# A two-layer hypergraph and edge-network kernel on one core: dense row statistics once per pair of octets, nine small VectorE operations per octet in place of seventeen, four x buffers

## Chip, core and metric

The kernel runs on one core of a Trainium2 chip. The metric is the device time of one execution in microseconds (us). In what follows PE is TensorE, DVE is VectorE, ACT is ScalarE, POOL is GpSimd, and SP is the engine that here only issues DMAs.

## What is computed

There are 100,000 nodes with 128 features and 25,000 edges sorted by destination. The two layers in short:

```python
gathered = x[src];  scores = gathered @ W0[0]
w = softmax of scores within each destination
x = layernorm(x + segment_sum(w * gathered, dst))              # first norm
bf  = ssp(ssp(exp(-128 (edge_weight - mu)**2) @ W1 + b1) @ W2 + b2)
msg = x[src] * edge_attr * bf * cutoff(edge_weight)
x = layernorm(x + ssp(segment_prod(msg, dst) @ W3 + b3))       # second norm
```

`ssp(v)` is softplus(v) - ln 2. Nodes without an edge get a product of ones, so their second layer adds one constant row, the same for all of them.

## The kernel before

**Three stretches.** 100,000 rows make 98 octets of 1,024 rows (8 tiles of 128 rows); 25,000 edges make 49 quads of 512. Stretch A1 has steps 0 to 48: step i normalizes octet i twice as if it had no edge (the dense part), and for quad i works out where each source row will be found, and its score. Between A1 and A2 stands a short serial softmax over chunks. Stretch A2 has steps 49 to 99: the other 49 octets, and for one quad per step the weighted running sum, a gather of the destination rows and a store to `node_rows`. Stretch B goes over the 49 quads again (second layer) and scatters the finished rows; it begins when all of A2 is stored.

**The dense part.** SP loads octet i into `xo` (two buffers). DVE takes row statistics (`dense_stats`, eight bn_stats), and `stats_part` makes the variance V and more from them with seven operations on 128x8. ACT `first_rstd` makes 1/deviation and the deviation. DVE `split_stats` splits four numbers per row into three bf16 parts with five operations on 128x32; PE `transpose_stats` transposes them and ACT `copy_stats` copies them out of PSUM. PE `fill` puts the octet into two PSUM banks by a float32 product with the identity, then adds the constant row; ACT `square_sums` squares and sums it (eight operations with an accumulator read each); PE `add_terms` adds mean and edge terms. DVE `second_variance` and `second_scale` make the second scale with five operations, between them ACT `second_rstd`. ACT `dense_out` scales the octet into `oo` (two buffers) and SP stores it.

**What sets the order.** Every engine runs its own program of steps, written out by hand, and waits on semaphores that count. In step i ACT does `dense_out(i-2)` first half, `first_rstd(i)`, `dense_out(i-2)` second half, `second_rstd(i-1)`, `square_sums(i)`, `copy_stats(i)`. PE does `fill(i)` (each half waits for ACT to have left the bank), `add_terms(i-1)`, `transpose_stats(i)` and the edge work. DVE does `second_variance(i-1)`, `split_stats(i)`, `second_scale(i-1)`, `dense_stats(i+1)` and `stats_part(i+1)`, with edge work placed between dependent small operations: in A1 `compare_sources`, four `use_found` and four `scores`, in A2 `weigh`, `node_sums` and `running_sum` (a scan). `Chain.settle` makes DVE wait for its own last result. SP loads octet i+1 in step i, when octet i-1 has been read by `dense_stats` and by `fill`.

Of the kernel before, what the change touches and what calls it, by code (L numbers as in the profile page):

```python
# [4 lines left out]
P = 128  # L5
OCT = 8
# [34 lines left out]

def straight(start, stop, body):


    for i in range(start, stop):
        body(i, i % 2, i // 2)


def back(i, slot, half, k):

    return i - k, (slot - k) % 2, half + (slot - k) // 2

# [26 lines left out]
def gnn_kernel(nc, x, src_tiles, dst_tiles, next_tiles, weight_tiles, src_flat, dst_flat, weight_flat, attr,  # L79
# [20 lines left out]
    with ctx:  # L100
# [84 lines left out]
        def take2(*free, **kw):  # L185
# [3 lines left out]
        xo, oo = take2(OCT, F), take2(OCT, F)  # L189
        st = take2(OCT, 6)  # L190
        (df, v2, dd, V, q1, q2, t1, t2, t3, t4, lnv, rstd, lnv2, rstd2, scale, qsum) = (
            take2(OCT) for _ in range(16))
        stats = take2(4, OCT)
        rest1, rest2 = take2(4 * OCT), take2(4 * OCT)
        parts = take2(P // 2, dt=BF16)
        statsT = take2(P // 2, dt=BF16)
        srcrow = take2(QE, dt=I32)
# [40 lines left out]
        x_in, o_stored = sem2("x_in"), sem2("o_stored")  # L238
# [41 lines left out]
        VAR_OPS, V_AT = 7, 6  # L280
        VAR2_OPS, VAR2_AT, SCALE_AT = 5, 4, 5
        SPLIT_OPS = 5
# [6 lines left out]
        A1 = (0, 4, 4 + (NQ - 4) // 2 * 2, NQ)  # L289
        a2lo = NQ + 4 + NQ % 2  # L290
        A2 = (NQ, a2lo, max(a2lo, NO - 2), NO + 2)
# [7 lines left out]
        def _(sp):  # L299
            def load_dense(i, slot, half):  # L300
                wait_past(sp, bn_done, i - 1)
                wait_past(sp, d_filled[1], i - 1)
# [4 lines left out]
                sp.dma_start(xo[slot], rows_).then_inc(x_in[slot], 16)  # L307

            load_dense(0, 0, 0)
            sp.dma_start(src_i[:, :], src_tiles).then_inc(idx_in, 16)  # L310
# [27 lines left out]
            def ahead(i, slot, half):  # L338
                return i + 1, 1 - slot, half + slot
# [7 lines left out]
            def step_a1(i, slot, half):  # L347
                n, s, h = ahead(i, slot, half)
                if live(n, NQ):
                    load_sources(n, s, h)  # L350
                load_dense(n, s, h)
                k, s, h = back(i, slot, half, 2)
                if live(k, NO):
                    store_dense(k, s, h)

            def step_a2(i, slot, half):
                n, s, h = ahead(i, slot, half)
# [994 lines left out]
```

## Time and profile before

| what | value |
|---|---|
| median of 3 runs | 1242.13 us (1241.67 to 1243.03) |
| the profiled execution's own time | 1246.01 us |
| its span, first to last instruction | 1244.2 us |
| DVE busy | 1153.1 us, 93% |
| ACT busy | 1021.3 us, 82% |
| POOL / PE busy | 804.1 us / 729.9 us |
| mean granted TensorE clock | 0.826 of full |

Busy time of an engine is the time in which at least one of its instructions runs; instructions of one engine overlap, so what one costs is read from start to start. A mean over the span mixes the three stretches.

### The profile page before, as it was taken

The numbers are of one execution on the slowest core, as the hardware profiler recorded it, in microseconds if no ns is written. First come the engines' busy times: TensorE is split into PE (matmuls) and PEld (weight loads), VectorE is DVE, ScalarE is ACT, GpSimd is POOL, SyncE is SP. The second block draws the span as 40 slices with busy tenths as digits, with TensorE's granted clock in tenths as the row PEclk, the third lists the DMA queues.
The fourth block names the chain that finished last, engine by engine and source line by source line (L and its number), as shares of the span: only waits on it lengthen the run. The fifth ranks groups of instructions, "written<-read, shape, count | busy, mean of one in ns | idle before, by whom it ended". The sixth has DMA issues, their size and how long they took to land.

```text
span 1244.2 us, 23033 instructions
## 1 busy us (share of the span) xinstructions
PE 729.9 (59%) x2883; PEld 369.8 (30%) x2913; DVE 1153.1 (93%) x5654; ACT 1021.3 (82%) x3977; POOL 804.1 (65%) x788
## 2 busy tenths in 40 slices
PE   0676677667646666677674355555555565655551
PEld 0333333333323333333332133323223232322320
DVE  6999999999979999999985699999999999999993
ACT  1788888989748889888886588889898888889883
POOL 6777767770006666666665767777777777777634
PEclk9999999999969999998988667676676867677685
DMA  4688888886538888988887333444444433344420
GB/s 138 192 261 254 257 255 261 255 264 219 181 113 284 288 285 302 289 286 277 294 272 237 111 102 107 118 123 125 127 127 123 126 118 120 122 128 129 129 82 30
DMA packets 162495, 233.59 MB, mean 188 GB/s; under 512 B 22551, under 2 KB 102942, under 8 KB 162422
## 3 DMA queue, kind: packets, MB, share of 16 engines
q1 hardware_dynamic: 137334, 194.15, 48.4%
q0 software_dynamic: 25088, 38.81, 11.7%
q14 instruction: 69, 0.57, 0.1%
q8 instruction: 4, 0.07, 0.0%
HBM read 168.40 MB, written 77.09 MB: 197 GB/s over the span
## 4 chain that ended last, share of the span: by engine, by line
POOL 28%; DVE 24%; issue 18%; DMA 15%; ACT 7%; PE 6%; SPq 2%; DVEq 0%; ACTq 0%; POOLq 0%
POOL out_dram L473 16%; DMA work<-in_x 14%; POOL gathered L434 12%; DVE work L506 7%; ACT work L1070 4%; PE bank L1197 4%; DVE work L796 3%; DVE junk L706 2%; DVE junk L694 1%; ACT ajunk L1047 1%; DVE work L684 1%; PE bank L1198 1%; DVE work L525 0%; SPq L336 0%; DVE work L642 0%
## 5 line engine op out<-in xcount | busy, mean ns | idle before, releaser
L434 POOL DMA_INDIRECT work<-in_x,xd_idx x196 | 196.3, 1002 | 206.6 <-DVE work L810 158.3
L1197 PE MATMUL bank<-work,ident 128*128 128x512 f32 x392 | 241.2, 700 | 117.4 <-ACT work L1070 103.8
L434 POOL DMA_INDIRECT gathered<-node_rows,row_idx x196 | 212.9, 1086 | 67.2 <-issue 67.2
L473 POOL DMA_INDIRECT out_dram<-work,out_idx x196 | 194.5, 992 | 89.5 <-issue 57.3
L434 POOL DMA_INDIRECT gathered<-in_x,src_i x196 | 200.1, 1021 | 68.4 <-issue 61.7
L1047 ACT ACTIVATE ajunk<-bank 128x128 f32<-128x128 f32 x784 | 204.9, 289 | 31.9 <-PE bank L1198 16.2
L1293 PE MATMUL bank<-work,w2s 128*128 128x512 f32 x98 | 100.8, 1132 | 215.5 <-DVE work L965 215.5
L1070 ACT ACTIVATE work<-bank,work 128x128 f32<-128x128 f32 x784 | 224.7, 383 | 2.2 <-issue 0.6
L506 DVE BATCH_NORM_STATS2 work<-work 128x6 f32<-128x128 f32 x784 | 169.5, 278 | 20.4 <-DMA work<-in_x 19.3
L1047 ACT ACTIVATION_READ_ACCUMULATOR ajunk<-bank 128x1 f32 x784 | 172.4, 220 | 0.0
L1197 PEld LDWEIGHTS bank<-work,ident 128*128 128x128 f32 x392 | 65.7, 206 | 195.0 <-ACT work L1070 134.5
L1113 ACT ACTIVATE work<-work,ones 128x512 f32<-128x512 f32 x147 | 105.8, 720 | 1.7
L1297 PE MATMUL bank<-work,w1s 128*128 128x512 f32 x98 | 91.7, 1039 | 17.9 <-ACT work L1162 17.9
L1111 ACT ACTIVATE work<-work 128x512 f32<-128x512 f32 x147 | 91.6, 623 | 1.7
L1293 PEld LDWEIGHTS bank<-work,w2s 128*128 128x128 f32 x98 | 24.1, 306 | 228.4 <-DVE work L965 129.0
L1304 PEld LDWEIGHTS bank<-w3s,work 128*128 128x128 f32 x392 | 73.0, 259 | 34.8 <-issue 31.3
L1169 ACT ACTIVATE work<-work 128x128 f32<-128x128 f32 x196 | 80.1, 479 | 1.8 <-DVE work L1000 1.8
L1278 PE MATMUL bank<-ident,work 128*128 128x128 f32 x196 | 34.0, 299 | 75.3 <-DVE work L796 75.2
L1198 PE MATMUL bank<-c,ones_bf 128*128 128x512 bf16 x169 | 70.1, 415 | 0.0
L1304 PE MATMUL bank<-w3s,work 128*128 128x128 f32 x392 | 68.7, 334 | 0.5 <-issue 0.4
L954 DVE BATCH_NORM_STATS2 work<-gathered 128x6 f32<-128x128 f32 x196 | 53.9, 275 | 13.8 <-DMA gathered<-node_rows,row_idx 13.8
L694 DVE SCALAR_TENSOR_TENSOR junk<-bank,src_code,iota 128x128 f32<-128x128 f32 x196 | 66.3, 339 | 0.0
(208 smaller groups left out, 2047.0 us busy)
## 6 DMA issues: line engine op xcount, KB each, us to landing
work<-in_x SPq DMA_DIRECT2D x98, 512.0 KB
out_dram<-work SPq DMA_DIRECT2D x97, 512.0 KB
work<-in_src_flat SPq DMA_DIRECT2D x49, 256.0 KB, 5.4
work<-decay_flat SPq DMA_DIRECT2D x49, 256.0 KB
node_rows<-work SPq DMA_DIRECT2D x49, 256.0 KB
work<-in_weight_flat SPq DMA_DIRECT2D x49, 256.0 KB, 4.0
work<-cont_flat SPq DMA_DIRECT2D x49, 256.0 KB, 3.9
work<-in_attr SPq DMA_DIRECT2D x48, 256.0 KB, 2.8
```

The costliest lines, as they stand in the source:

```text
L434: nc.gpsimd.indirect_dma_start(dst, None, table, bass.IndirectOffsetOnAxis(ap=idx[:, t:t + 1], axis=0), bounds_check=bound, oob_is_err=Fal ...
L473: nc.gpsimd.indirect_dma_start(out, bass.IndirectOffsetOnAxis(ap=out_idx[:, t:t + 1], axis=0), o[s][:, j, :], None, bounds_check=last_node ...
L506: ins = v.bn_stats(st[s][:, j, :], xo[s][:, j, :])
L1047: qs_c.add(a(ajunk[:, j % 2, :], D[s][j // QUAD][:, (j % QUAD) * P:(j % QUAD + 1) * P], ACT.Square, accum_out=qsum[s][:, j:j + 1]))
L1070: ins = a(oo[s][:, j, :], D[s][b][:, (j % QUAD) * P:(j % QUAD + 1) * P], ACT.Copy, scale=scale[s][:, j:j + 1])
L1111: chain.add(a(l, l, ACT.Exp, scale=-1.0))
L1113: chain.add(a(l, l, ACT.Ln, bias=one))
L1197: mm(D[s][b][:, :], ident[:, :], xo[s][:, QUAD * b:QUAD * (b + 1), :], start=True, stop=False)
L1198: mm(D[s][b][:, :], ones_bf[:, :], c3[:, :, :], start=False, stop=True).then_inc(d_filled[b], 1)
L1293: mm(Z2[qs][:, :], w2[:, :], h1, start=True, stop=True).then_inc(z2_done, 1)
L1297: mm(Z1[s][:, :], w1[:, :], e0, start=True, stop=True).then_inc(z1_done, 1)
L1304: ins = mm(Z3[qs][:, j * P:(j + 1) * P], prod[qs][:, j * P:(j + 1) * P], w3[:, :], start=False, stop=(j == QUAD - 1))
```

## The change

The row statistics' combination, `first_rstd`, the split, the transposes and `copy_stats` are done once for a pair of octets p, with operands twice as wide; `stats_part` makes one addition of two kinds at once and one squaring of two kinds (5 operations per pair). `split_stats` has two more operations, which prepare `u`, so that `second_variance` and `second_scale` have three per octet instead of five. That makes 5 + 7 + 2x3 = 18 per pair. There are four `xo` buffers, `dense_stats` works two octets ahead and SP loads three ahead. The small edge operations that stood between parts of a split now stand alone in odd steps. The comparison of sources and its load take 98 partitions instead of 128.

```diff
-        xo, oo = take2(OCT, F), take2(OCT, F)
+        xo, oo = [take(OCT, F) for _ in range(4)], take2(OCT, F)
-            def load_dense(i, slot, half):
-                wait_past(sp, bn_done, i - 1)
-                wait_past(sp, d_filled[1], i - 1)
+            def load_dense(i, k, r):
+                wait_past(sp, bn_done, i - 3)
+                wait_past(sp, d_filled[1], i - 3)
...
             load_dense(0, 0, 0)
+            load_dense(1, 1, 0)
...
-                sp.dma_start(srcrow[slot], src_flat[bass.ds(i * QE, QE)].partition_broadcast(P)
+                sp.dma_start(srcrow[slot], src_flat[bass.ds(i * QE, QE)].partition_broadcast(H)
...
-            def stats_part(i, s, between):
-
+            def stats_part(p, between):
+
+                s = p % 2
+                pieces = st[s].rearrange("p (o j) c -> p o j c", o=2)
+                df, v2 = stats[s][:, :, 4, :], stats[s][:, :, 5, :]
                 between(0)
-                dve.wait_ge(bn_done, i + 1)
-                var.begin(i)
-                twice_mean = stats[s][:, 3, :]
-                var.add(v.tensor_tensor(twice_mean, st[s][:, :, 1], st[s][:, :, 4], ALU.add))
-                var.add(v.tensor_tensor(df[s], st[s][:, :, 1], st[s][:, :, 4], ALU.subtract))
-                var.add(v.tensor_tensor(v2[s], st[s][:, :, 2], st[s][:, :, 5], ALU.add))
+                dve.wait_ge(bn_done, 2 * p + 2)
+                var.begin(p)
+                var.add(v.tensor_tensor(stats[s][:, :, 3:6:2, :].rearrange("p o c j -> p o j c"),
+                                        pieces[:, :, :, 1:3], pieces[:, :, :, 4:6], ALU.add))
+                var.add(v.tensor_tensor(df, pieces[:, :, :, 1], pieces[:, :, :, 4], ALU.subtract))
                 between(1)
                 var.settle()
-                var.add(v.tensor_tensor(dd[s], df[s], df[s], ALU.mult))
-                var.add(v.tensor_tensor(q1[s], twice_mean, twice_mean, ALU.mult))
+                both = stats[s][:, :, 3:5, :].rearrange("p o c j -> p o (c j)")
+                var.add(v.tensor_tensor(sq[s], both, both, ALU.mult))
...
             def second_variance(i, s, between):
 
-                dve.wait_ge(c_r, 3 * i + 3)
-                dve.wait_ge(c_var, VAR_OPS * (i + 1))
+                p, o = i // 2, i % 2
+                dve.wait_ge(c_split, SPLIT_OPS * (p + 1))
                 dve.wait_ge(c_qsum, OCT * i + OCT)
                 var2.begin(i)
-                var2.add(v.tensor_tensor(t1[s], V[s], rstd[s], ALU.mult))
-                var2.add(v.tensor_tensor(t2[s], qsum[s], q2[s], ALU.subtract))
+                var2.add(v.tensor_tensor(t3[s], qsum[s], u[p % 2][:, o, :], ALU.add))
...
             def step_a1(i, s, h):
                 k, ks, kh = back(i, s, h, 1)
                 if live(k, NO):
-                    second_variance(k, ks, lambda n: compare_sources(i, s, h) if n == 0 else use_found(k, 0))
+                    second_variance(k, ks, lambda n: compare_sources(i, s, h))
                 else:
                     compare_sources(i, s, h)
-                split_stats(i, s, lambda n: use_found(k, n + 1) if n < QUAD - 1 and live(k, NO) else None)
+                if i % 2 == 0:
+                    split_stats(i // 2, lambda n: use_found(k, n) if live(k, NO) else None)
+                elif live(k, NO):
+                    for n in range(QUAD):
+                        use_found(k, n)
+                dense_stats(i + 2, range(QUAD))
                 if live(k, NO):
                     second_scale(k, ks)
-                dense_stats(i + 1, 1 - s, h + s, range(OCT))
-                stats_part(i + 1, 1 - s, lambda n: scores(i, s, h, n))
+                dense_stats(i + 2, range(QUAD, OCT))
+                if i % 2:
+                    stats_part((i + 1) // 2, lambda n: scores(i, s, h, n))
+                else:
+                    for n in range(QUAD):
+                        scores(i, s, h, n)
...
+                pair = k % 2 == 0 and live(i, NO)
+                if pair:
+                    first_rstd(p, ps)
...
+                if pair:
+                    copy_stats(p, ps)
```

On DVE, a step of A1 before the change, from `second_variance` to the first score. L641 to L652 are the small operations of the second scale and of the split, L684 is `compare_sources`, L694 and L698 are `use_found`, L506 is bn_stats.

```order
L642 TENSOR_TENSOR work<-work 128x8
L684 TENSOR_SCALAR work<-work 128x512 x2
L645 SCALAR_TENSOR_TENSOR work<-work,cneg 128x8
L694 SCALAR_TENSOR_TENSOR junk,hit<-bank,src_code,iota 128x128
L648 TENSOR_TENSOR work<-work 128x8
L664 CAST work<-work 128x32
L694 SCALAR_TENSOR_TENSOR junk,hit<-bank,src_code,iota 128x128
L698 COPY tile<-bank 128x2
L667 TENSOR_TENSOR work<-work 128x32
L694 SCALAR_TENSOR_TENSOR junk,hit<-bank,src_code,iota 128x128
L670 CAST work<-work 128x32
L694 SCALAR_TENSOR_TENSOR junk,hit<-bank,src_code,iota 128x128
```

The same place after the change, in an odd step of A1: L661, L664 and L668 are the three operations of the second scale, L713 and L717 are `use_found`, L523 is bn_stats, L725 is `scores`.

```order
L661 TENSOR_TENSOR work<-work 128x8
L703 TENSOR_SCALAR work<-work 98x512 x2
L664 TENSOR_TENSOR work<-work 128x8
L713 SCALAR_TENSOR_TENSOR junk,hit<-bank,src_code,iota 128x128 x2
L717 COPY tile<-bank 128x2
L713 SCALAR_TENSOR_TENSOR junk,hit<-bank,src_code,iota 128x128 x2
L717 COPY tile<-bank 128x2
L523 BN_STATS work<-work 128x6 x4
L668 TENSOR_TENSOR work<-work 128x8
L523 BN_STATS work<-work 128x6 x4
L725 SCALAR_TENSOR_TENSOR junk,score<-gathered,w 128x128
L535 TENSOR_TENSOR work<-work 128x2x8x2
```

In the odd step no split stands any more; the four accumulating operations of `use_found` follow each other. On ACT, two steps of A1 before; L1070 is `dense_out`, L1054 to L1056 `first_rstd`, L1037 and L1038 `second_rstd`, L1047 `square_sums`, L1062 `copy_stats`.

```order
L1070 ACTIVATE work<-bank,work 128x128 x4
L1054 ACTIVATE work<-work,epst 128x8
L1055 ACTIVATE work<-work 128x8
L1056 ACTIVATE work<-work 128x24
L1070 ACTIVATE work<-bank,work 128x128 x4
L1037 ACTIVATE work<-work,ceps 128x8
L1038 ACTIVATE work<-work 128x8
L1047 ACTIVATE ajunk,work<-bank 128x128 x8
L1062 ACTIVATE work<-bank 128x128
```

And after, an even step and the odd one behind it (L1101 is `dense_out`, L1084 to L1086 `first_rstd`, L1067 and L1068 `second_rstd`, L1077 `square_sums`, L1093 `copy_stats`).

```order
L1101 ACTIVATE work<-bank,work 128x128 x4
L1084 ACTIVATE work<-work,epst 128x16
L1085 ACTIVATE work<-work 128x16
L1086 ACTIVATE work<-work 128x2x24
L1101 ACTIVATE work<-bank,work 128x128 x4
L1067 ACTIVATE work<-work,ceps 128x8
L1068 ACTIVATE work<-work 128x8
L1077 ACTIVATE ajunk,work<-bank 128x128 x8
L1093 ACTIVATE work<-bank 128x256
L1101 ACTIVATE work<-bank,work 128x128 x8
L1067 ACTIVATE work<-work,ceps 128x8
L1068 ACTIVATE work<-work 128x8
```

Four of ACT's instructions stand in every second step only and are wider; the odd step has nothing between the halves of `dense_out`.

## Rows read from the trace of the kernel before

**Rows 1.** The page: spans of the engines, and GB/s by 40ths of the span.

```profile
PE 729.9 (59%) x2883; PEld 369.8 (30%) x2913; DVE 1153.1 (93%) x5654; ACT 1021.3 (82%) x3977; POOL 804.1 (65%) x788
...
GB/s 138 192 261 254 257 255 261 255 264 219 181 113 284 288 285 302 289 286 277 294 272 237 111 102 107 118 123 125 127 127 123 126 118 120 122 128 129 129 82 30
```

**Rows 2.** Busy time by stretch: us, engines' busy (instructions), PEclk, DMA share, GB/s.

```profile
36.71:340.12 303.41, 211.31 (x1198) 102.23 (x1220) 295.99 (x2192) 267.20 (x1449) 183.66 (x181) 0.95 0.79 245
358.10:675.00 316.90, 220.71 (x832) 104.12 (x833) 290.83 (x1362) 274.34 (x1477) 188.27 (x188) 0.93 0.86 282
692.00:1244.00 552.00, 289.39 (x830) 158.78 (x833) 525.38 (x1947) 470.72 (x1027) 397.79 (x383) 0.70 0.38 114
```

**Rows 3.** DVE's groups by shape, 100 to 300 us (in A1).

```profile
L506 DVE BATCH_NORM_STATS2 work<-work 128x6 f32<-128x128 f32 x258 | 53.0, 278 | 4.2 <-DMA work<-in_x 3.8
...
L670 DVE CAST work<-work 128x32 bf16<-128x32 f32 x32 | 5.5, 171 | 0.0
L516 DVE TENSOR_TENSOR work<-work 128x8 f32<-128x8 f32 x32 | 5.5, 171 | 0.0
```

**Rows 4.** DVE's groups by shape, 420 to 640 us (in A2).

```profile
L506 DVE BATCH_NORM_STATS2 work<-work 128x6 f32<-128x128 f32 x275 | 62.6, 279 | 7.7 <-DMA work<-in_x 7.3
...
L810 DVE TENSOR_TENSOR work<-bank,work 128x512 f32<-128x512 f32 x35 | 23.9, 682 | 0.0
```

**Rows 5.** ACT's waits, 100 to 300 us, then 420 to 640 us: total, times, longest.

```profile
ACT work L1054 <- DVE work L525: 7.8, 19, 1.1
ACT ajunk L1047 <- PE bank L1198: 2.6, 4, 0.8
ACT work L1037 <- DVE work L648: 1.7, 6, 0.3
```

```profile
ACT work L1054 <- DVE work L525: 9.2, 19, 1.0
ACT ajunk L1047 <- PE bank L1198: 6.5, 13, 0.8
```

**Rows 6.** DVE in order of time in A1: start us, duration us, instruction.

```profile
200.36 0.17 DVE L673 TENSOR_TENSOR work<-work 128x32 f32<-128x32 f32 x1
200.57 0.18 DVE L676 CAST work<-work 128x32 bf16<-128x32 f32 x1
...
200.74 1.64 DVE L506 BATCH_NORM_STATS2 work<-work 128x6 f32<-128x128 f32 x8
```

**Rows 7.** ACT in order of time in A1, from one step's end into the next.

```profile
201.99 0.33 ACT L1062 ACTIVATE work<-bank 128x128 bf16<-128x128 f32 x1
202.15 1.20 ACT L1070 ACTIVATE work<-bank,work 128x128 f32<-128x128 f32 x4
...
203.53 0.30 ACT L1054 ACTIVATE work<-work,epst 128x8 f32<-128x8 f32 x1 [0.17 <-DVE work L525]
...
204.09 1.12 ACT L1070 ACTIVATE work<-bank,work 128x128 f32<-128x128 f32 x4
```

**Rows 8.** PE in order of time in A2, at two granted clocks.

```profile
505.56 1.13 PE L1197 MATMUL bank<-work,ident 128*128 128x512 f32 x2 [0.17 <-ACT work L1070]
506.52 0.38 PE L1198 MATMUL bank<-c,ones_bf 128*128 128x512 bf16 x1
...
510.70 1.92 PE L1197 MATMUL bank<-work,ident 128*128 128x512 f32 x2
512.41 0.63 PE L1198 MATMUL bank<-c,ones_bf 128*128 128x512 bf16 x1
```

**Rows 9.** DVE at the end of A1: accumulating operations without small ones between.

```profile
339.24 0.35 DVE L694 SCALAR_TENSOR_TENSOR junk<-bank,src_code,iota 128x128 f32<-128x128 f32 x1
339.51 0.08 DVE L694 DVE_READ_ACCUMULATOR junk<-bank,src_code,iota 128x1 f32 x1
```

**Rows 10.** The start: DVE's wait for the tables.

```profile
10.01 0.26 DVE L539 TENSOR_SCALAR xd_idx<-dst_i 128x196 int32<-128x196 int32 x1 [3.17 <-DMA prev_c<-in_dst_flat]
```

**Rows 11.** Busy time 420 to 640 us, columns as in rows 2.

```profile
420.00:640.00 220.00, 153.30 (x588) 72.64 (x587) 206.20 (x968) 192.32 (x1038) 138.97 (x139) 0.94 0.89 288
```

More of the change, by code:

```diff
@@ L39, in sweep, with sweep4 @@
         body(i, i % 2, i // 2)
+def sweep4(eng, start, lo, hi, stop, body):
+    for i in range(start, min(lo, stop)):
+        body(i, i % 4, i // 4)
+    if hi > lo:
+        with eng.Fori(lo // 4, hi // 4) as r:
+            for k in range(4):
+                body(4 * r + k, k, r)
+    for i in range(max(hi, lo), stop):
+        body(i, i % 4, i // 4)
 def straight(start, stop, body):
@@ L532, in nothing @@
                 pass
-            dense_stats(0, 0, 0, range(OCT))
-            stats_part(0, 0, nothing)
+            dense_stats(0, range(OCT))
+            dense_stats(1, range(OCT))
+            stats_part(0, nothing)
             dve.wait_ge(idx_in, 16)
@@ L667, in split_stats @@
                 split.add(v.tensor_tensor(rest1[s], whole, a0, ALU.subtract))
+                split.add(v.scalar_tensor_tensor(u[s], t1[s], cneg2[:, :], q2[s], ALU.add, ALU.subtract))
                 between(1)
@@ L818, in step_a2, with rows, beside_split @@
                 qw, sw, hw = back(i, s, h, NQ)
[L820 to L830 removed]
+                def rows(*tiles):
+                    if live(i + 2, NO):
+                        dense_stats(i + 2, tiles)
+                def beside_split(n):
+                    if n == 0:
+                        if live(qn, NQ):
+                            node_sums(qn, sn, hn_)
+                    else:
+                        rows(2 * n - 2, 2 * n - 1)
                 def scan(n):
@@ L834, in scan, with weighted @@
                         running_sum(qr, sr, hr)
+                def weighted(n):
+                    if live(qw, NQ):
+                        weigh(qw, sw)
                 if live(k, NO):
-                    second_variance(k, ks, sums)
+                    second_variance(k, ks, weighted)
                 else:
-                    sums(0)
-                    sums(1)
-                if live(i, NO):
-                    split_stats(i, s, more)
-                else:
-                    more(0)
-                    more(1)
+                    weighted(0)
+                if i % 2 == 0 and live(i, NO):
+                    split_stats(i // 2, beside_split)
+                else:
+                    for n in range(4):
+                        beside_split(n)
                 if live(k, NO):
                     second_scale(k, ks)
-                if live(i + 1, NO):
-                    dense_stats(i + 1, 1 - s, h + s, range(4, OCT))
-                    stats_part(i + 1, 1 - s, scan)
+                rows(6, 7)
+                if i % 2 and live(i + 1, NO):
+                    stats_part((i + 1) // 2, scan)
                 else:
```

228 lines of the change are left out of this document (112 added, 116 removed).

## The prediction, made before the changed kernel ran

> **What bounds the kernel now.** I read the page first. DVE is busy for 93% of the span, ACT 82%, POOL and PE far less [rows 1], so DVE is the suspect; but a mean over three unlike stretches can't say what a step waits for. Next the busy time by stretch [rows 2]: A1 lasts 303 us, A2 317 us, B 552 us. The change touches nothing in B, which I leave as it is. In A1 DVE works 296 of 303 us, in A2 291 of 317, and A2 loads the DMA engines to a share of 0.86.
>
> The length of a step comes from counting. DVE's groups hold 258 bn_stats in 200 us of A1, eight per step, so 32.25 steps of 6.20 us [rows 3]; in 220 us of A2 there are 35 operations of a kind that occurs once a step, so 6.29 us [rows 4]. Who fills that step? DVE's only wait of size in these two stretches is for an x load, 4.2 us and 7.7 us in all, so its own work is (200 - 4.2) / 32.25 = 6.07 us and (220 - 7.7) / 35 = 6.07 us a step: DVE is the bound in both. The question that decides the forecast is who comes next. ACT's waits for others add up to 7.8 + 2.6 + 1.7 = 12.1 us in A1 and 9.2 + 6.5 = 15.7 us in A2 [rows 5]. The rest of the window is its own, instructions and waits for its own last results: (200 - 12.1) / 32.25 = 5.83 us and (220 - 15.7) / 35 = 5.84 us a step. So a faster DVE gains only 0.25 us a step before ACT is the bound, unless ACT gets shorter too.
>
> **DVE's part.** What a small operation costs is not its duration of 0.17 us but its distance to the next start: L676 starts at 200.57, the bn_stats two operations later at 200.74, so 0.085 us each [rows 6]. Where an operation waits for the one just before it, as L676 for L673, it is 0.21 us [rows 6]. Seventeen at 0.085 and one such stall of 0.12 extra make 1.57 us a step. After the change nine per octet cost 0.77 us. Their extra width: the 128x512 addition lasts 682 ns and the 128x8 one 171 ns, so (682 - 171) / 504 = 1.0 ns an element [rows 3, 4]; per pair five operations of the split grow by 32 elements, seven others by 8 to 24, about 0.25 us, so 0.12 us an octet. DVE's small work falls from 1.57 to 0.89 us, a gain of 0.68 us and an own step of 5.39 us. For A2 I take the same gain, which also gives 5.39 us.
>
> The Trainium skill (VectorE: DVE Perf Modes, section "The DRAIN you can't avoid") advises to minimize the number of operations because each one's pipeline flush has to be waited out. If each of the eight operations saved were worth the 0.17 us that it lasts, DVE would gain 1.36 us a step; rows 6 show half of that from start to start, and since ACT comes next the time forecast here would be the same by either.
>
> Back-to-back accumulating operations are new: in odd steps four `use_found` follow each other, in even steps four `scores`. Before, small operations started while the accumulator was read. At the end of A1 one such pair stands alone: 339.24 to the read at 339.51 [rows 9], 0.27 us, so I cost nothing for it. The upper end is the read's 0.08 us for each of eight, 0.6 us a step.
>
> **ACT's part.** `copy_stats` takes 0.16 us (201.99 to 202.15) and `first_rstd` 0.56 us (203.53 to 204.09) [rows 7], 0.72 us a step. Once per pair, that is a saving of 0.36 us an octet if width is free and 0.28 us if the wider copy lasts twice as long; I take 0.30. ACT's own step becomes 5.53 us in A1 and 5.54 us in A2, and ACT is the bound in both. That DVE then gains 0.68 instead of 0.6 is worth nothing.
>
> **Waits.** ACT waited for DVE's variance (L1054 behind L525) 19 times in each stretch [rows 5]. This wait goes: in even steps V of a pair was made at the end of the step before by a DVE that now has 0.15 to 0.3 us of room, and in odd steps `first_rstd` doesn't stand. DVE's wait for x goes too, since the load is asked for one step earlier relative to its use. What stays is ACT's wait for `fill`. PE can fill the second half bank only when ACT has left it: at 505.56 it starts and at 506.90 it is done, 1.34 us. At the lower of the clock's two levels, 1.2 instead of 2.4 GHz, the product pair alone takes 1.92 instead of 1.13 us, and the half bank is ready after 2.34 us (510.70 to 513.04) [rows 8]; ACT has then done its share in between and stands, up to 0.8 us a time, 0.08 us a step in A1 and 0.19 in A2 on average [rows 5]. A DVE-bound step took some of that in; an ACT-bound one doesn't. I take 0.15 and 0.25. For the hand-over between ACT and a DVE only 0.15 us shorter I add 0.05, a guess. `second_variance` now waits for the pair's split, done at least a step earlier. In odd steps of A2 `node_sums` comes only about 0.8 us after the scan whose transposes it needs, which DVE's slack covers; without that cover it is up to 0.5 us in every second step, part of the upper end.
>
> **DMA.** A2 moves 288 GB/s at a share of 0.89 [rows 11]; all of the share would be 324 GB/s. 6.29 us at 288 GB/s are 1.81 MB a step, which at 324 GB/s last 5.59 us. So DMA stands right behind ACT. In A1 the share is 0.79 [rows 2], and the load of sources shrinks by a quarter; it has room. POOL is busy 139 us in 35 steps, 4.0 us each [rows 11], below ACT too.
>
> **Start.** The second x load now stands ahead of the tables, 0.5 MB or 1.6 us at 324 GB/s. DVE waits for these tables already, 3.17 us until 10.01 [rows 10], and the second octet's statistics fit in. I count 1.5 us.
>
> **Sum.** A1: 5.53 + 0.15 + 0.05 = 5.73 us against 6.20, times 48 steps, -22.6. A2: 5.54 + 0.25 + 0.05 = 5.84 against 6.29, times 49, -22.0. Start +1.5. Together -43 us. The profiled execution itself took 1246.0 us (span 1244.2 and 1.8 around it), which gives 1203. It lay 3.9 us above the median of 1242.1; against the median it is 1199 us.
>
> **Rivals.**
> *More than that.* Shorter steps leave PE shorter gaps, and the granted clock of 0.93 in A2 [rows 2] rises to full. Then the PE waits go (0.15 and 0.25) and the hand-over costs nothing: A1 5.53, A2 held by DMA at 5.6: -32 - 34 + 1.5, so 1178 us. For it: fill is fast whenever the clock is full. Against: A1, where PE has more to do, dips too (0.95 [rows 2]). The Trainium skill (TensorE: Matmul & The Clock Gate, section "HAM oscillation — how this bites in real kernels") has it that idle gaps of PE bring the throttle back and fewer gaps keep the clock up; rows 8 show PE's gap and the half clock side by side once, which is no proof.
> *A transfer or DVE holds it.* The fastest 40th of the span moved 302 GB/s [rows 1]. If that is the ceiling, A2's step is 6.0 us and A2 gives 14 instead of 22 us: 1207 us. If the accumulating operations also cost their 0.6 us, DVE's step in A1 is 5.99 and A1 gives 10 instead of 23 us; both together 1220 us. For it: the DMA share is already 0.89. Against: four buffers smooth what two did not.
> *The change does nothing.* ACT and DVE may be bound through each other, each small result handed over late; then a shorter DVE only waits longer for `second_rstd` and the step stays near 6.2: 1240 to 1244 us. Against: 12.1 us of waits in 200 is all that ACT shows.
> *Slower.* The half clock. If PE ran at it in every step, ACT would stand 0.8 us each time: 5.54 + 0.05 + 0.8 = 6.39 us, 0.1 to 0.2 above now, so +15 and +1.5: 1258 us. It decides from about four steps in five at the half clock; now the granted clock is 0.95 and 0.93 [rows 2], and the number of products per step is as before.
>
> **How the numbers follow.** The forecast 0.52; more 0.15; a transfer or DVE 0.24; nothing 0.05; slower 0.04. The likeliest case gives 1199 us. The range reaches down to near the second case, since its parts can come singly, and up past the third: 1180 to 1222 us. 0.2% of this time is 2.5 us, about what a measurement of this kernel can tell from no change. Faster by more holds the first three and a little of the fourth, 0.91; within it 0.05; slower 0.04.
>
> **What the profile after would show.** DVE's share in A1 and A2 falls below 0.95 and it waits for ACT (the sums of `square_sums`, or `second_rstd`), while ACT's busy time per step is about 0.3 us less and its waits for L525's successor are gone. Steps last 5.7 and 5.8 us. The x wait is gone. The DMA share of A2 is above 0.93. B is 552 us within 3. I am wrong if ACT keeps more than 0.5 us of waits a step, if the dips in the granted clock change in number much, or if the A2 step stops at 6.0 with a DMA share near 0.9, which would mean that the transfers, not the engines, set it.

## The result, and the profile after

The changed kernel takes 1160.42 us (median of four executions, of which three lie at 1158.86, 1159.46 and 1161.38 us) against 1241.9 us: ratio 0.9346 [0.933, 0.9362]. A fourth execution took 3070.87 us; it counts as a slow run and is left out of the ratio, and why it was slow isn't known. The gain is 81.5 us where 43 were forecast, and 1160 lies outside the range of 1180 to 1222. The profiled execution took 1159.46 us, 86.6 less than the one of before.

From the page of the changed kernel, GB/s by 40ths of the span as in [rows 1]:

```profile
GB/s 174 163 289 280 271 281 282 278 286 273 81 289 348 346 341 348 315 327 338 327 165 105 112 122 111 117 133 115 116 136 122 114 135 130 115 129 136 120 70 28
```

Busy time by stretch, columns as in [rows 2]: A1, the serial softmax, A2, B:

```profile
36.00:301.00 265.00, 194.83 (x1200) 101.59 (x1222) 263.13 (x1810) 245.76 (x1353) 191.33 (x182) 0.99 0.85 270
301.00:319.00 18.00, 4.61 (x18) 2.58 (x19) 11.53 (x29) 2.79 (x10) 0.00 (x0) 0.54 0.02 6
319.00:586.00 267.00, 199.64 (x808) 99.57 (x828) 243.27 (x960) 250.16 (x1377) 188.65 (x188) 0.99 0.98 329
586.00:1157.00 571.00, 287.68 (x814) 160.45 (x837) 529.11 (x1962) 473.52 (x1034) 408.30 (x392) 0.69 0.40 115
```

The edges of such windows are set by hand; the last `node_sums` of A2 starts at 588.8 us, behind this one's edge. Two instructions that stand in every trace cut the stretches better: the reciprocal of the softmax on DVE, behind A1, and the first bn_stats of B.

| from, to | before | after | difference |
|---|---|---|---|
| start to reciprocal (A1 and what lies ahead of it) | 354.3 us | 315.0 us | -39.3 us |
| reciprocal to first bn_stats of B (A2) | 334.9 us | 286.7 us | -48.2 us |
| from there to the end (B) | 555.0 us | 556.0 us | +1.0 us |

So the whole gain is in the two stretches that the change touches, and they gave 1.7 and 2.2 times the forecast -23 and -22. A step of A1 is now 5.41 us (265 us over its 49 steps). One of A2 is 5.39: `node_sums` starts 49 times from 329.9 to 588.8 us. (The expectations below have 5.34 for it, from a window of 267 us over 50 steps.)

Three signs in these rows differ from what the prediction took as given: DVE is busy for 263.1 of 265 us in A1, which speaks against ACT as the bound there; the granted clock is 0.99 in both stretches; and A2 moves 329 GB/s at a share of 0.98, with 40ths of 348 GB/s above the "ceiling" of 324. What is waited for, 100 to 280 us, then 340 to 560 us (engine and line waited for: total, times, longest):

```profile
ACT ajunk L1077 <- ACT work L1068: 5.8, 31, 0.2
...
ACT ajunk L1077 <- PE bank L1233: 0.4, 2, 0.2
```

```profile
POOL work L451 <- DVE work L838: 9.5, 18, 1.2
...
ACT ajunk L1077 <- PE bank L1233: 0.4, 2, 0.2
```

ACT's wait for `fill`, 2.6 and 6.5 us in [rows 5], is 0.4 and 0.4. Its wait for the variance is gone from A1. DVE's wait for x, 4.2 and 7.7 us in [rows 3, 4], has left both lists; over the whole kernel 1.9 us are left at the very start:

```profile
L523 DVE BATCH_NORM_STATS2 work<-work 128x6 f32<-128x128 f32 x784 | 171.9, 278 | 1.9 <-DMA work<-in_x 1.9
```

ACT in order of time in A1: the end of an even step, the odd step behind it and the next even one, some lines left out. The single line under them is from the kernel before and follows [rows 7]:

```profile
190.82 0.43 ACT L1093 ACTIVATE work<-bank 128x256 bf16<-128x256 f32 x1
191.09 2.24 ACT L1101 ACTIVATE work<-bank,work 128x128 f32<-128x128 f32 x8
...
196.96 0.39 ACT L1084 ACTIVATE work<-work,epst 128x16 f32<-128x16 f32 x1
...
197.63 1.12 ACT L1101 ACTIVATE work<-bank,work 128x128 f32<-128x128 f32 x4
198.63 0.31 ACT L1067 ACTIVATE work<-work,ceps 128x8 f32<-128x8 f32 x1
...
201.39 0.43 ACT L1093 ACTIVATE work<-bank 128x256 bf16<-128x256 f32 x1
```

```profile
205.25 0.30 ACT L1037 ACTIVATE work<-work,ceps 128x8 f32<-128x8 f32 x1
```

From `copy_stats` at 190.82 the next one follows at 201.39: 10.57 us for two steps, 5.28 each at most, where the prediction gave ACT 5.53 of its own. Four `dense_out` take 1.00 us from start to start (197.63 to 198.63). In [rows 7] the same four take 1.38 (202.15 to 203.53), and only 0.17 of the difference is listed as a wait. The profile counts an engine idle only from the end of its last instruction; a wait that is over before that end (the four last 1.20 us, the next could start after 1.00) is in no list.

### The profile page after: what moved, and what is told of

It is laid out like the page before. It is cut to its first block, busy times and chain, and to the rows that moved or that the text cites. A ratio compares the mean times of both kernels' runs of the same rounds, so it can differ in the third digit from the quotient of the medians.

```text
span 1157.7 us, 21481 instructions
## 1 busy us (share of the span) xinstructions
PE 689.8 (60%) x2844; PEld 366.2 (32%) x2913; DVE 1074.6 (93%) x4870; ACT 976.9 (84%) x3781; POOL 811.4 (70%) x788
## 4 chain that ended last, share of the span: by engine, by line
DVE 39%; issue 23%; POOL 23%; ACT 8%; DMA 5%; PE 1%; DVEq 1%; ACTq 0%; SPq 0%; another core or an unknown queue 0%; POOLq 0%
POOL gathered L451 18%; DVE work L973 5%; POOL work L451 5%; DVE work L914 4%; DVE work L985 4%; DMA work<-in_x,xd_idx 3%; ACT work L1101 3%; DVE work L920 3%; DVE work L984 3%; ACT ajunk L1077 3%; DVE work L1001 3%; DVE work L967 3%; DVE work L909 2%; DVE work L954 2%; DVE work L903 1%
## 5 line engine op out<-in xcount | busy, mean ns | idle before, releaser
L1232 PE MATMUL bank<-work,ident 128*128 128x512 f32 x392 | 220.0, 644 | 102.7 <-ACT work L1101 87.4
L451 POOL DMA_INDIRECT gathered<-in_x,src_i x196 | 205.9, 1051 | 69.9 <-issue 63.6
L1101 ACT ACTIVATE work<-bank,work 128x128 f32<-128x128 f32 x784 | 221.6, 417 | 4.2 <-DVE work L668 2.4
L1077 ACT ACTIVATE ajunk<-bank 128x128 f32<-128x128 f32 x784 | 204.6, 290 | 22.3 <-ACT work L1068 13.4
L523 DVE BATCH_NORM_STATS2 work<-work 128x6 f32<-128x128 f32 x784 | 171.9, 278 | 1.9 <-DMA work<-in_x 1.9
L1077 ACT ACTIVATION_READ_ACCUMULATOR ajunk<-bank 128x1 f32 x784 | 173.5, 221 | 0.0
L1141 ACT ACTIVATE work<-bank,b1c 128x512 f32<-128x512 f32 x49 | 33.7, 687 | 35.5 <-DVE work L903 33.4
L713 DVE SCALAR_TENSOR_TENSOR junk<-bank,src_code,iota 128x128 f32<-128x128 f32 x196 | 63.3, 341 | 0.0
L973 DVE TENSOR_TENSOR_SCAN work<-work 128x512 f32<-128x512 f32 x49 | 62.5, 1275 | 0.0
```

The lines of the kernel that those rows point to most:

```text
L451: nc.gpsimd.indirect_dma_start(dst, None, table, bass.IndirectOffsetOnAxis(ap=idx[:, t:t + 1], axis=0), bounds_check=bound, oob_is_err=Fal ...
L523: ins = v.bn_stats(st[i // 2 % 2][:, i % 2 * OCT + j, :], xo[i % 4][:, j, :])
L973: prod_c.add(v.tensor_tensor_scan(prod[s], d0, d1, start, ALU.mult, ALU.add))
L1077: qs_c.add(a(ajunk[:, j % 2, :], D[s][j // QUAD][:, (j % QUAD) * P:(j % QUAD + 1) * P], ACT.Square, accum_out=qsum[s][:, j:j + 1]))
L1101: ins = a(oo[s][:, j, :], D[s][b][:, (j % QUAD) * P:(j % QUAD + 1) * P], ACT.Copy, scale=scale[s][:, j:j + 1])
L1232: mm(D[s][b][:, :], ident[:, :], xo[k][:, QUAD * b:QUAD * (b + 1), :], start=True, stop=False)
```

## What the kernel before waited for: a loop through two x buffers

The kernel before once more, A1 in order of time, only the instructions that one x buffer passes through (SPq is SP's queue of DMAs):

```profile
200.73 0.33 SPq L307 DMA_DIRECT2D work<-in_x  x1
...
206.74 1.64 DVE L506 BATCH_NORM_STATS2 work<-work 128x6 f32<-128x128 f32 x8
...
209.32 0.17 DVE L525 SCALAR_TENSOR_TENSOR work<-work 128x8 f32<-128x8 f32 x1
...
209.52 0.30 ACT L1054 ACTIVATE work<-work,epst 128x8 f32<-128x8 f32 x1
...
210.08 1.12 ACT L1070 ACTIVATE work<-bank,work 128x128 f32<-128x128 f32 x4
...
211.25 1.12 PE L1197 MATMUL bank<-work,ident 128*128 128x512 f32 x2 [0.60 <-ACT work L1070]
...
212.22 0.38 PE L1198 MATMUL bank<-c,ones_bf 128*128 128x512 bf16 x1
212.82 0.33 SPq L307 DMA_DIRECT2D work<-in_x  x1
```

A load is issued; `dense_stats` and the variance follow on DVE, `first_rstd` and the second half of `dense_out` on ACT, then `fill` on PE, which frees the buffer for the load two octets on. From load to load these are 212.82 - 200.73 = 12.09 us for two steps, 6.05 us a step, beside the 6.07 that I had counted as DVE's own. That length alone shows nothing: with two buffers two loads into the same one lie two steps apart whatever sets the step. It is a bound only if no part of the round has slack. The parts behind the load follow each other closely here. The load itself is 6.01 us old when bn_stats begins. Where DVE did wait for one in A1, the load (issued at 188.12) was 6.35 us old:

```profile
194.47 1.64 DVE L506 BATCH_NORM_STATS2 work<-work 128x6 f32<-128x128 f32 x8 [0.31 <-DMA work<-in_x]
```

So there is little slack in it and often none. With four buffers the same chain may take four steps. The loop had also left its mark in the page of before, in the chain of work that ended last:

```profile
POOL 28%; DVE 24%; issue 18%; DMA 15%; ACT 7%; PE 6%; SPq 2%; DVEq 0%; ACTq 0%; POOLq 0%
POOL out_dram L473 16%; DMA work<-in_x 14%; POOL gathered L434 12%; DVE work L506 7%; ACT work L1070 4%; PE bank L1197 4%; DVE work L796 3%; DVE junk L706 2%; DVE junk L694 1%; ACT ajunk L1047 1%; DVE work L684 1%; PE bank L1198 1%; DVE work L525 0%; SPq L336 0%; DVE work L642 0%
```

Of 1244 us, 14% lie on x loads (L307), though DVE waits for them only 4 to 8 us a window. In A1 the chain takes up such a load in about every third step, and DVE's work in the others. That is no proof; the experiments test it.

## The experiments

All were timed in three rounds beside the kernel before on the same chip; a ratio is to that kernel, whose median in the three groups was 1244.4, 1244.1 and 1238.9 us. The changed kernel wasn't timed again beside them, so a difference from it in microseconds can be off by some 4 us. Parts of a gain by stretch are between the reciprocal and B's first bn_stats, as in the table above, from one profiled execution each; that of before took 4 us more than its median, so a part is good to a few us. "DVE-light" means that scores of three of four tiles are left out in A1, and `weigh` and `node_sums` treat one of four tiles in A2.

**Less DVE work in the kernel before** (`before_light`). If DVE alone is the bound, less DVE work must show.

```diff
+                if j:                    # in scores
+                    return
...
-                v.tensor_tensor(bx[s], G[:, QUAD * q:QUAD * q + QUAD, :],
+                n = QUAD if q < 2 else 1
+                v.tensor_tensor(bx[s][:, 0:n, :], G[:, QUAD * q:QUAD * q + n, :],
```

> The kernel before with less DVE work and nothing else: in A1 one of the four scores per step is computed (0.64 us a step less by the distance of 0.21 us from start to start), in A2 the weighting and the node sums take one of four tiles from the third quad on (0.76 us less), so its output differs in these parts. The small operations, both x buffers and ACT's program stay. Theory 1 (ACT's own work in a step of the kernel before was about 5.49 us and not 5.83, since short waits vanish under the tail of the instruction before them, so that DVE was the only bound): steps of 5.5 to 5.7 us, 50 to 65 us less than the kernel before. The forecast's reading (ACT needs 5.83 us by itself): steps of 5.9 to 6.0 us and 20 to 30 us less. Theory 2 (the two x buffers were a bound of their own, hidden behind DVE): DVE gets no faster than 5.9 us and waits for x more than 0.3 us a step.

Measured: 1247.22 us, ratio 1.0025 [1.0007, 1.0044]. No gain at all in the whole. By stretch A1 is 7.6 us shorter (reciprocal at 346.65 us) and A2 8.0 us longer. Its waits, 420 to 640 us:

```profile
DVE work L506 <- DMA work<-in_x: 29.6, 25, 2.2
```

The window of 220 us holds 177 us of DVE's work, where it held 206 [rows 11]; the wait for x has grown from 7.3 to 29.6 us. In A2 the time that DVE saves it spends waiting for the load, so there DVE was no bound. Why A2 got longer is open. In A1 the wait for x hardly grew (5.7 us in 200), and 7.6 us, 0.16 a step of the 0.64 expected, did show: in A1 DVE was a bound, as the prediction had it.

**Four x buffers alone** (`before_x4`): the kernel before, with its loads three octets ahead.

```diff
-        xo, oo = take2(OCT, F), take2(OCT, F)
+        xo, oo = [take(OCT, F) for _ in range(4)], take2(OCT, F)
-                wait_past(sp, bn_done, i - 1)
-                wait_past(sp, d_filled[1], i - 1)
+                wait_past(sp, bn_done, i - 3)
+                wait_past(sp, d_filled[1], i - 3)
```

> The kernel before with four x buffers, loads three octets ahead, and every operation on DVE, ACT and PE as it was. Theory 1: only DVE's waits for x go, 0.13 us a step in A1 and 0.22 us in A2, less 1.5 us at the start, so 10 to 18 us less than before, steps of 6.07 us. Theory 2 (the buffers are what let the changed kernel run): 30 us less or more. A third one (the changed kernel gains from a TensorE clock that no longer dips): here the clock stays as before, 0.95 and 0.93 in the two stretches, unless the dips came from late x loads.

Measured: 1222.57 us, ratio 0.9824 [0.9799, 0.9849], so about -22 us, between the two theories' ranges. Two windows of this kernel:

```profile
36.70:340.00 303.30, 217.28 (x1230) 104.67 (x1228) 297.07 (x2208) 266.68 (x1450) 187.27 (x182) 0.94 0.78 245
...
360.00:655.00 295.00, 197.99 (x809) 94.30 (x809) 280.00 (x1311) 265.98 (x1427) 187.67 (x188) 0.97 0.89 292
```

These windows have about the length of those of before; by the two marks A1 lost 8.3 us (reciprocal at 346.04) and A2 16.8. DVE's listed waits for x were worth about 0.13 us a step in A1 and 0.22 in A2, so 6 and 11 us. A2 gained half as much again as its waits. DMA's part of the chain that ended last fell from 15% to 1%.

**Both at once in the kernel before** (`before_light_x4`): the two edits above together, none of the pairing.

```diff
+                if j:                    # in scores
+                    return
...
-                wait_past(sp, bn_done, i - 1)
+                wait_past(sp, bn_done, i - 3)
```

> The kernel before with less DVE work, as in the run before_light (one of four scores; one of four tiles in the weighting and the node sums), and with four x buffers besides, as in before_x4. Loop theory, formed on the two runs before: with two x buffers a load of 6 us, its bn_stats and variance on DVE (2.7), first_rstd (0.6), the second half of dense_out (1.1) and the fill of that half bank (1.5) follow each other before the load two octets on can be asked for, 12 us for two steps, so that DVE and this loop each hold a step at 6.0 us or more, and taking away one gives little. Then both together give much: ACT's own 5.49 us or DVE's 5.4 us become the bound, steps of 5.5 to 5.6 us, 1165 to 1190 us. If the gains only add up (0 for less DVE work and 22 us for the buffers), 1222 us. The forecast's reading of ACT (5.83 us by itself): 1205 to 1215 us.

Measured: 1193.79 us, ratio 0.9602 [0.9579, 0.9625], about -50 us where the edits alone gave +3 and -22. By stretch, A2 gave 35.8 us where the edits alone gave +8.0 and -16.8: there the limits lie side by side, and only taking both away pays. A1 gave 16.9 where they gave 7.6 and 8.3: there the gains add up, and less DVE work is worth about the same with two buffers as with four (8.7). The total is a little above the range expected for the loop, since DVE's saving in A1 was small; I take it that scores left out uncover small operations that wait for each other, which isn't shown. In A2 of this kernel ACT is the busiest engine, 169 of 180 us:

```profile
420.00:600.00 180.00, 131.32 (x518) 62.31 (x533) 163.80 (x883) 168.79 (x943) 125.19 (x126) 0.99 0.97 321
```

**The changed kernel with loads one octet later** (`after_x3`), so that of four buffers three are in use.

```diff
-                wait_past(sp, bn_done, i - 3)
-                wait_past(sp, d_filled[1], i - 3)
+                wait_past(sp, bn_done, i - 2)
+                wait_past(sp, d_filled[1], i - 2)
```

> The changed kernel with SP waiting for one octet more before each x load, as if there were three x buffers. Loop theory: the load of an octet that ends a pair is asked for after a fill only one step before its bn_stats, and the same 12 us chain then spans two steps again, so about 6.0 us a step, 45 to 65 us over the changed kernel. Theory that buffers only smooth late transfers: 0 to 10 us over it.

Measured: 1213.96 us, ratio 0.9755 [0.9728, 0.9781]: 53.5 us slower than the changed kernel (51 by the ratios), 22 of them in A1 and 35 in A2. DVE waits for x again, 100 to 300 us and 400 to 600 us:

```profile
DVE work L523 <- DMA work<-in_x: 15.2, 16, 2.6
```

```profile
DVE work L523 <- DMA work<-in_x: 27.5, 23, 2.3
```

DVE's busy time in A1 and A2 is that of after (265 and 244 us, against 263 and 243); one step less of lead costs nearly two thirds of the gain (53.5 of 81.5 us). DMA's part of the chain that ended last is 16% again. This is the strongest single piece of evidence for the loop. The four corners, in per cent of the kernel before: buffers alone -1.8; the pairing with three buffers -2.5 (it needs a step more of lead than before, so it isn't quite the pairing alone); both -6.5, more than the sum. The granted clock was 0.93 and 0.95 here; `before_warm` below has what such a dip was worth in the kernel before.

**Eight more small operations on DVE per step** (`after_dve8`): eight additions of 128x8 behind the first operation of `second_variance`.

```diff
+                for n in range(8):
+                    v.tensor_tensor(spare[:, n, :], ones[:, 0:OCT], ones[:, OCT:2 * OCT], ALU.add)
```

> The changed kernel with eight additions on 128x8 added per step that nobody reads, in the place where the second variance begins. Theory 1: DVE is the bound in A1, so 8 x 0.085 = 0.68 us a step come back there in full, 33 us; in A2 DVE has some 0.4 us of room, so about 0.3 to 0.4 us a step, 15 to 20 us; together 45 to 55 us over the changed kernel. The forecast's reading (ACT is the bound with 0.15 us of room for DVE): also near 0.5 us a step. If ACT or the transfers were the bound in both, under 20 us.

Measured: 1199.72 us, ratio 0.9627 [0.9609, 0.9646], +39 us. DVE in A1, and the window of A1:

```profile
202.86 0.15 DVE L662 TENSOR_TENSOR work<-work 128x8 f32<-128x8 f32 x1
202.93 0.73 DVE L664 TENSOR_TENSOR spare<-ones 128x8 f32<-128x8 f32 x8
```

```profile
36.00:330.00 294.00, 219.14 (x1224) 107.64 (x1223) 293.01 (x2196) 251.94 (x1355) 188.16 (x183) 0.92 0.79 244
```

A1 grew by 28.7 us (reciprocal at 343.75) with DVE busy in 293 of 294: 28.7 / 48 = 0.60 us for eight, 0.075 each. In order of time the eight stand between 202.93 and 203.59, 0.66 us. So a small operation costs its distance of 0.08 us, not its 0.15, and in A1 nearly all of it shows: DVE had at most 0.06 us of room a step. (POOL, whose gathers of sources take 5.2 to 5.4 us a quad, is no bound of A1 in the changed kernel: it is done with them 25 us before A1 ends, and stands from 286 to 331 us until the first `node_sums`.) The whole came below the 45 to 55 expected, since less shows in A2: 15.6 us there, about half of what was added.

**Less DVE work in A2 of the changed kernel** (`after_light`): `weigh` and `node_sums` on one of four tiles, as in `before_light`; A1 unchanged.

```diff
-                v.tensor_tensor(U[s], psR[:, :].rearrange("p (a b) -> p a b", b=F), xd[s], ALU.add
+                n = QUAD if q < 2 else 1
+                v.tensor_tensor(U[s][:, 0:n, :], psR[:, 0:n * F].rearrange("p (a b) -> p a b", b=F),
+                                xd[s][:, 0:n, :], ALU.add
```

> The changed kernel with the weighting and the node sums taking one of four tiles in A2 from the third quad on (0.76 us of DVE a step less; the output is wrong there), A1 as it is. Theory: DVE is not the bound of A2 any more, but POOL at 5.22 us with ACT at 5.28 us close by, so at most 5 us less. If DVE still holds A2: 15 us less or more.

Measured: 1159.41 us, ratio 0.9351 [0.9333, 0.9368] against 0.9346: no change. DVE isn't the bound of A2.

**One more fill of 128x512 on POOL per quad** (`after_pool1`), behind the gathers of the destination rows.

```diff
+                wait_past(pool, spare_set, q)
+                nc.gpsimd.memset(spare[:, :], 0.0).then_inc(spare_set, 1)
```

> The changed kernel with one memset of 128x512 more on POOL behind the four gathers of each quad in A2; its duration will be read from the trace, an estimate from the other fills is 0.3 to 0.6 us. Theory: POOL's four gathers at 1.305 us from start to start, 5.22 us, are what holds A2's step at 5.34 us now, so nearly the whole memset shows, 49 times its distance to the next gather, 15 to 25 us. If DVE or ACT holds A2: under 6 us.

Measured: 1176.96 us, ratio 0.9492 [0.9473, 0.9511], +16.5 us (+18 by the ratios), 17.7 of them in A2. POOL in A2, first of the changed kernel, then of this one:

```profile
447.06 1.00 POOL L451 DMA_INDIRECT work<-in_x,xd_idx  x1 [0.30 <-issue]
448.36 1.00 POOL L451 DMA_INDIRECT work<-in_x,xd_idx  x1 [0.30 <-issue]
```

```profile
445.92 1.00 POOL L452 DMA_INDIRECT work<-in_x,xd_idx  x1 [0.30 <-issue]
446.92 0.54 POOL L469 MEMSET spare<- 128x512 f32 x1
447.62 1.00 POOL L452 DMA_INDIRECT work<-in_x,xd_idx  x1 [0.17 <-issue]
```

Each gather is busy 1.00 us and starts 1.305 after the last; the 0.30 between them is "issue", time in which it waits for nothing that shows. Four are 5.22 us a step, not 4.0. The fill lengthens one distance from 1.30 to 1.70, so 0.40 a step; 0.40 times 49 steps is 20, and nine tenths of that show. So POOL, with a busy share of 0.71 in A2, bounds that stretch, with little room left to it.

**More work on ACT** (`after_act1`, `after_act2`): one copy of 128x128 behind `second_rstd`; two copies ahead of it.

```diff
+                    a(spare[:, :], ones[:, :], ACT.Copy)
```

> The changed kernel with one ACT copy of 128x128 more per step, 0.25 us from start to start, read by nobody. Theory: ACT's own step is 10.57 / 2 = 5.28 us, so it is the bound in A2 (5.34 us), where the whole 0.25 us shows, 12 us, and has 0.14 us of room in A1 (5.42), where 0.1 us shows, 5 us: 15 to 20 us over the changed kernel. If the transfers hold A2 at their share of 0.98: 3 to 7 us.

Measured: 1161.62 us, ratio 0.9342 [0.9319, 0.9365], no change where 15 to 20 us were expected. This says nothing on the bound: ACT stands for its own last result behind L1068 (0.19 us a step listed, 0.40 from start to start), and the copy fell into that gap. The first square then started 0.46 us behind the start of `second_rstd`'s last operation, in place of 0.40. The second kernel puts the work where nothing is waited for:

```diff
+                    for j in range(2):
+                        a(spare[:, j * F:(j + 1) * F], ones[:, :], ACT.Copy)
```

> The changed kernel with two ACT copies of 128x128 ahead of second_rstd in each step, where ACT has no bubble (the one copy of the run after_act1 fell into ACT's wait for its own last result and cost only 0.06 us). Theory: 0.4 to 0.5 us a step are added to ACT's own 5.28 us, which makes ACT the bound at 5.7 to 5.8 us in both stretches, 30 to 42 us over the changed kernel. If ACT had the room that its idle time in the profile seems to give (it is busy 250 of 267 us in A2, 0.34 us a step), under 15 us.

Measured: 1198.18 us, ratio 0.9671 [0.9647, 0.9694], +38 us (+40 by the ratios). ACT in A1 of this kernel:

```profile
205.78 0.63 ACT L1119 ACTIVATE spare<-ones 128x128 f32<-128x128 f32 x2
206.17 0.42 ACT L1068 ACTIVATE work<-work,ceps 128x8 f32<-128x8 f32 x1
```

Two copies are 0.40 us. 5.28 + 0.40 = 5.68 against steps of 5.41 and 5.39 would be 0.27 and 0.29 a step, 13 us in A1 and 14 in A2. A2 grew by 14.4. A1 grew by 23.3 (reciprocal at 338.31), 10 more than that. The granted clock of A1 was 0.94 here, `fill` was late again, and ACT's listed waits for it (its first square behind PE's last product of the bank) are 9.5 us in 15 times between 60 and 330 us, against 0.4 in the changed kernel: about the 10 us that are left over. ACT stands about 0.1 us behind the bound in both stretches, though it is busy for only 0.93 and 0.94 of them.

**The clock by itself** (`before_warm`): five more small products per step on PE, into a bank that is not read, in the kernel before.

```diff
+                for _ in range(n):       # n = 5, in every step of A1 and A2
+                    mm(bank[:, 0:2 * P], ones_bf[:, :], c3[:, 0:2, :], start=True, stop=True)
```

> The kernel before with five idle products of 128x128 by 256 columns more in each step on PE, read by nobody, in A1 behind the search and in A2 ahead of the transposes. Clock theory (a good part of the changed kernel's gain is that its granted clock no longer dips): the granted clock of A1 and A2 goes from 0.95 and 0.93 to 0.97 or more and the time falls by 5 to 15 us. Loop theory (the clock follows from shorter steps and is a small part): whatever the clock does, within 5 us of before.

Measured: 1233.87 against 1238.92 us, ratio 0.9952 [0.9934, 0.997], -5 to -6 us. A1 and A2:

```profile
36.70:340.00 303.30, 233.40 (x1472) 118.65 (x1470) 296.36 (x2197) 267.93 (x1449) 184.80 (x180) 1.00 0.79 245
358.00:675.00 317.00, 225.28 (x1074) 117.43 (x1072) 288.80 (x1354) 274.31 (x1468) 194.72 (x195) 0.98 0.86 288
```

The granted clock rose from 0.95 and 0.93 [rows 2] to 1.00 and 0.98, and the time fell by 0.5%, where the ranges of the two theories meet. In the kernel before, a full clock is worth 5 to 6 us. What it is worth in the changed kernel, where other limits lie close, no run isolates; the waits for `fill` in `after_act2`, 9.5 us at 0.94, give the size of a dip where ACT is the bound.

**Half of the dense stores** (`after_halfstore`): rows of 64 of 128 partitions are not stored.

```diff
-                    sp.dma_start(rows_, oo[slot]).then_inc(o_stored[slot], 16)
+                    sp.dma_start(rows_[0:64], oo[slot][0:64]).then_inc(o_stored[slot], 16)
```

> The changed kernel storing only 64 of the 128 partitions of each dense octet, so half of these output rows are left out and 256 KB a step less are moved. If the transfers bound A2: its step falls towards ACT's 5.28 us and below what it is by more than 1%, 5 to 15 us less. Theory (ACT is the bound there): within 4 us of the changed kernel.

Measured: 1160.12 us, ratio 0.9328 [0.9307, 0.9349]. A2 of this kernel:

```profile
319.00:586.00 267.00, 201.21 (x809) 99.62 (x830) 243.80 (x962) 249.94 (x1378) 188.00 (x188) 0.99 0.91 280
```

280 in place of 329 GB/s at the same time: a DMA share of 0.98 was no bound.

**Sources on 128 partitions again** (`after_p128`): the comparison, its load and its product as before the change.

```diff
-        srcrow = take2(QE, parts=H, dt=I32)
+        srcrow = take2(QE, dt=I32)
...
-                sp.dma_start(srcrow[slot], src_flat[bass.ds(i * QE, QE)].partition_broadcast(H)
+                sp.dma_start(srcrow[slot], src_flat[bass.ds(i * QE, QE)].partition_broadcast(P)
```

> The changed kernel with the sources loaded and compared on 128 partitions again. All theories: the DVE instruction takes its 512 elements in each partition whatever their number, and in A1 the DMA engines have room, so within 2 us of the changed kernel. Were the transfers a bound in A1, the 64 KB a step would cost 0.2 us each, about 10 us.

Measured: 1161.41 us, ratio 0.9326 [0.9308, 0.9343]. The 98 partitions are worth nothing that shows.

## Why the prediction was wrong in size, point by point

**"DVE is the bound in both."** This held in A1 and failed in A2. It was read from DVE's small waits. A second limit of about the same length stood beside DVE, the loop through two x buffers, and the buffers were priced only at the waits of [rows 3, 4]. In A2 less DVE work gained nothing, four buffers 16.8 us and both 35.8; `after_x3` loses 53.5. The forecast's mechanism, that ACT stops the gain, would also have held without the loop, so this step alone doesn't make the error in size.

**"The rest of the window is its own": ACT 5.83 us a step, and "ACT is the bound in both".** This is the step that made the error. ACT's time without listed waits held others' time: 0.38 us between two halves of which 0.17 was listed, and 0.16 behind the second half (204.09 to 205.25 before, 197.63 to 198.63 after). A pair of steps after the change takes 10.57 us, so at most 5.28 a step is its own, not 5.53. The saving itself was sized well: `copy_stats` takes 0.27 us (190.82 to 191.09) and `first_rstd` 0.67 (196.96 to 197.63) once per pair, 0.94 against twice 0.72, so 0.25 per octet where 0.30 was taken. DVE holds A1 (`after_dve8`), POOL A2 (`after_pool1`), and ACT is close behind both (`after_act2`).

**DVE's part, 6.07 to 5.39 us.** Right for A1: its step is 5.41 us, with DVE busy for 0.99 of it. Not for A2, where it was taken over: DVE is busy for 243 of 267 us there, and `after_light` with 0.76 us less a step changes nothing. That A2's step is 5.39 as well is chance. The distance of 0.085 us per small operation is 0.075 by time and 0.08 in order of time. The Trainium skill (VectorE: DVE Perf Modes, section "The DRAIN you can't avoid") has the next operation wait until the pipeline is empty, and adds that one that is not held starts earlier; `after_dve8` has 0.075 us for each, half of what it lasts, so here they start earlier.

**Back-to-back accumulating operations.** Right to cost nothing: the four `scores` of the even step start every 0.21 us and the `use_found` every 0.27, read included. The upper end of 0.6 us a step is gone.

**Waits, 0.20 and 0.30 us a step.** Wrong: the prediction had ACT's waits for `fill` grow from 0.08 and 0.19 us a step, at a clock of 0.95 and 0.93; the clock rose to 0.99 and they fell to 0.4 us in each window. That is the condition of the rival "more than that", and it came true. `before_warm` prices the clock in the kernel before at 5 to 6 us. The Trainium skill (TensorE: Matmul & The Clock Gate, section "HAM oscillation — how this bites in real kernels") says that idle gaps of PE bring the throttle back and that work without them keeps the clock up; `before_warm` agrees, 0.95 to 1.00 in A1, and `after_dve8`, with steps of A1 about 0.6 us longer, had 0.92 there.

**DMA, a floor of 5.59 us a step.** Wrong: 324 GB/s came from 288 divided by a share of 0.89, and 348 were moved. By 1.81 MB and 348 GB/s the floor is 5.20 us, and `after_halfstore` shows that it doesn't hold.

**POOL, 4.0 us a step.** Wrong: 5.22 us, since the 0.30 between gathers is no idle time. With ACT at 5.28 and DMA at 5.20 it stands beside both.

**Start, +1.5 us.** Not seen: A1 with all that lies ahead of it is 39.3 us shorter, which its steps alone nearly give: (6.20 - 5.41) times 48 are 37.9.

**B unchanged within 3 us.** Right, 555.0 and 556.0 us from its first bn_stats to the end.

With the two limits that the runs show, and no waits, the sum would have been (6.20 - 5.39) times 48 in A1 and (6.29 - 5.22) times 49 in A2: -39 and -52 against the -39.3 and -48.2 of the table. This sum is made after the runs and foretells nothing. It also explains why the rival of 1178 us was too slow: it kept ACT at 5.53 and the transfers at 5.6. Left open: what share each single edit has can't be said, since the gains in A2 don't add up; why A2's step is 0.17 us longer than POOL's four gathers, of which its waits for DVE's `node_sums` (9.5 us in 220, in place of the usual gap) are a part; and why `before_light` made A2 longer.

## What to carry to other kernels

For each buffer that is used in turn, add up one full round, each part at its own length without slack, and divide it by the steps it may take. (The distance from load to load won't do; it is that many steps always.) If that comes near the step, the engine that seems to be the bound may not be alone, and more buffers and less work can pay much more together than each alone, as in A2 here. Ask of each stretch by itself: in A1 the same two edits simply added up. Measure a stretch between two instructions that every version has, not by windows set by hand. Take an engine's own step from its fastest stretches, from start to start, not from the window less its listed waits, and count a queue's regular gaps between its instructions as its own. A transfer ceiling taken from a share is a guess: half the bytes of one stream tell in one run whether it binds.

## What the runs showed of the hardware

A gather issued by POOL takes 1.00 us of its time, and the next starts 0.30 us later though nothing that shows is waited for. The core moved 348 GB/s over a 40th of the span, and A2 as a whole 329 at a share of 0.98, without being held by it. An operation of 128x8 on DVE lasts 0.15 to 0.17 us and the next starts after 0.08; an accumulating operation of 128x128 with its read takes 0.21 (both operands in SBUF) or 0.27 us (one in PSUM). On ACT four `dense_out` follow each other in 1.00 us, while their busy time reads 1.12 to 1.20.
